# The first cross attention of a twelve-block decoder on one Trainium2 core: from pairs of tiles in three stages to single tiles in steps

## The chip, the cores and the metric

The program runs on one core of one Trainium2 chip, as one launch. The metric is device time in microseconds: the median of three runs before the change is 1753.9 us (1748.42 to 1759.35). TensorE (PE) multiplies and transposes, VectorE (DVE) and ScalarE (ACT) work on SBUF and PSUM, GpSimd (POOL) works on SBUF, SyncE (SP) issues the transfers. The engines run their own instruction streams in order and meet by semaphores.

## The reference

Twelve post-norm blocks are applied to x, 32 sequences of 64 tokens of width 128: an attention, a cross attention and a feed-forward network, four times, each as `x = layernorm(x + block(x))`. The change touches the second block only, a cross attention in two directions between x ("char") and the given context ("subword"), mixed by a gate:

```python
Q_char, K_sub, V_sub = x @ Wq_c.T + bq_c, ctx @ Wk_s.T + bk_s, ctx @ Wv_s.T + bv_s
char2sub = softmax(Q_char @ K_sub.T / sqrt(128)) @ V_sub
Q_sub, K_char, V_char = ctx @ Wq_s.T + bq_s, x @ Wk_c.T + bk_c, x @ Wv_c.T + bv_c
sub2char = softmax(Q_sub @ K_char.T / sqrt(128)) @ V_char
gate = sigmoid(concat(char2sub, sub2char) @ Wg.T + bg)
x = layernorm(x + gate * char2sub + (1 - gate) * sub2char)
```

The softmax runs over the 64 tokens of the same sequence. Everything is float32.

## The kernel before, in words

The 2048 tokens are 16 tiles of 128 tokens (two sequences each). A tile belongs to one of two streams (even tiles s = 0, odd tiles s = 1), and each stream has its own SBUF buffers and four PSUM banks (`ps[s]`), so two tiles at a time can be under work without sharing memory; a later tile of a stream reuses them. The state stays in SBUF (`state`), and so do the weights, which SP loaded long before. Blocks follow one another: each engine starts a block when all tiles of the one before are done (`tile_done`).

In the cross attention (phase `L0_CROSS`, functions `cross0_*`) a turn is a pair of tiles. `piped3` calls `body(tail, middle, front)` for every turn: the front pair is staged, transposed and projected, the middle pair (one turn older) is scored and soft-maxed, the tail pair (two turns older) is mixed, gated, added and normed. Each engine has its own body, and the order in the body is the order on the engine.

- POOL: for the front pair copies context and state into `cs` and `xs` (`stage_pool`, L324 and L327), after the middle's scores; for the tail the power of the variance (`norm_pool`, L347).
- PE: `mix` of tail 0, `project_values` and `score` of middle 0, then the same for stream 1; then `turn_x_pe` (L332) of the front and the transposes of the mixed heads (L1483); then `project` of front 0, the transpose of the weights (L1491), `gate_logits` of both tail tiles, `project` of front 1 and the other transpose. All other matmuls are recorded at the helper's line, L313. A float32 matmul shows as two matmul instructions, called passes here: `project` is 8 passes, `gate_logits` 6 (two of them the bias row), `mix` 4, `score` 8, and `project_values` 16, eight of which add the value bias as a product of a row of ones with the bias row (L1441). Turning the context needs no transposition (`ctxT` comes transposed).
- ACT: the copies of the values (L1521), of x transposed (L337), of the weights (L1511) and of the mixed heads (L1531) out of PSUM, the exponentials of the softmax (L1506) and of the gate (L1539).
- DVE: `normal_heads` (L1554, the division by the sum of weights), `shift` (L1563 and L1565, maximum and subtraction), `paths_diff` (L1579), `bias_qk` (L1571), `sums` (L1585 and L1589), `mix_paths` (L1594, L1598, L1602, L1606), then for the pair the sum with the state (L377), its statistics (L383, L386, L389) and the norm itself (L395). For most of these steps it takes both tiles of the pair one behind the other, with the next operation on the first tile only then.

The third driver is `by_tile_steps` (L279): the blocks with wide heads (`wide_f` and `wide_l1`) already run by it. It calls `step(tile)` once for each tile; in one step each engine does its pieces for tiles of different age, `tile(0)` the newest, `tile(k)` the one k steps older.

Of the kernel before, what the change touches and what calls it, by code (L numbers as in the profile page):

```python
# [32 lines left out]
P = 128  # L33
# [49 lines left out]
    "resid_ready": NARROW, "ln_bias": NARROW, "sums_ready": WIDE + (L0_CROSS,), "gate_exp": (L0_CROSS,), "gate_den": (L0_CROSS,), "gate_ready": (L0_CROSS,),  # L83
    "paths_diff": (L0_CROSS,), "diff_gated": (L0_CROSS,), "y_mixed": (L0_CROSS,),
# [32 lines left out]
def program(nc, packs, dram, out):  # L117

    with ExitStack() as ctx:
# [98 lines left out]
        vo_made, vo_kept = sem("vo_made"), sem("vo_kept")  # L218
        bias_made, bias_kept, values_blank = sem("bias_made"), sem("bias_kept"), sem("values_blank")
# [1183 lines left out]

        def cross0_pool(pool):
            def run(ph):
# [5 lines left out]
                def body(tail, middle, front):  # L1413
                    if front:
                        for s in STREAMS:
                            if middle:
                                middle.wait("scores_ready", s)
                            stage_pool(front, s, state, context=True)
                    if tail:
                        for s in STREAMS:  # L1420
                            norm_pool(tail, s)
                piped3(pool, (ph,), body)
            return run

        def cross0_tensor(pe):
            def run(ph):
                pe.wait_ge(loaded["x0"], 16)

                def project(t, s):
                    t.wait("xT_ready", s)  # L1430
                    for n, (name, src) in enumerate((("wq_c", xT[s]), ("wk_s", cs[s]), ("wq_s", cs[s]),
                                                     ("wk_c", xT[s]))):
                        last = mm(bank(s, 1, n * P, (n + 1) * P), part("x0", name), src[:, :])
                    last.then_inc(signal["projected"], 1)

                def project_values(t, s):
                    for way, (name, src) in enumerate((("wv_s", cs[s]), ("wv_c", xT[s]))):
                        for b in range(SEQS):
                            o = ps[s][way * S:(way + 1) * S, 0, (1 + b) * P:(2 + b) * P]
# [11 lines left out]

                def mix(t, s):
                    t.wait("values_ready", s, alone=True)
# [4 lines left out]
                    last.then_inc(signal["mixed"], 1)  # L1458

# [7 lines left out]
                def body(tail, middle, front):  # L1467
                    for s in STREAMS:
                        if tail:
                            mix(tail, s)  # L1470
                        if middle:
                            middle.wait("qk_ready", s)
                            project_values(middle, s)
                            score(middle, s)
                    for s in STREAMS:
                        if front:
                            if middle:
                                middle.wait("values_ready", s)
                            turn_x_pe(front, s)
                        if tail:  # L1480
                            tail.wait("heads_normal", s)
                            for way in range(2):
                                last = nc.tensor.transpose(bank(s, 3, (2 + way) * P, (3 + way) * P),  # L1483
                                                           both_mixed(s)[:, way * D:(way + 1) * D], ident)
                            last.then_inc(signal["heads_turned"], 1)
                    for s in STREAMS:
                        if front:
                            project(front, s)
                        if middle:
                            middle.wait("probs_ready", s)  # L1490
                            nc.tensor.transpose(bank(s, 2, P, 2 * P), both_probs(s), ident)\  # L1491
                                .then_inc(signal["probs_turned"], 1)
                        if tail and s == 0:
                            for o in STREAMS:
                                gate_logits(tail, o)
                    if tail:
                        for s in STREAMS:
                            tail.wait("gate_exp", s)
                piped3(pe, (ph,), body)
            return run  # L1500

        def cross0_scalar(act):
            def run(ph):
# [9 lines left out]
                def body(tail, middle, front):  # L1513
                    if middle:
                        for s in STREAMS:
                            middle.wait("v_projected", s)
                            if tail:
                                tail.wait("mixed", s)
                            for way in range(2):
                                rows = slice(way * S, (way + 1) * S)  # L1520
                                last = nc.scalar.copy(both_values(s)[rows, :, way, :],  # L1521
                                                      ps[s][rows, 0, P:3 * P].rearrange("p (b d) -> p b d", b=SEQS))
                            last.then_inc(signal["values_ready"], 1)
                        weights_exp(middle, 0)
                    if front:
                        for s in STREAMS:
                            turn_x_act(front, s, False)
                    if tail:
                        for s in STREAMS:
                            tail.wait("heads_turned", s)  # L1530
                            nc.scalar.copy(outT[s][:, :, :].rearrange("p w t -> p (w t)"), bank(s, 3, 2 * P, 4 * P))\  # L1531
                                .then_inc(signal["headsT_ready"], 1)
                    if middle:
                        weights_exp(middle, 1)
                        turned(middle, 0)
                    if tail:
                        for s in STREAMS:
                            tail.wait("y_ready", s)
                            nc.scalar.activation(gate[s][:, :], bank(s, 3, 0, P), ACT.Exp, scale=-1.0)\  # L1539
                                .then_inc(signal["gate_exp"], 1)  # L1540
                    if middle:
                        turned(middle, 1)
                piped3(act, (ph,), body)
            return run

        def cross0_vector(dve):
            def run(ph):
                dve.wait_ge(loaded["x0"], 16)
                dve.wait_ge(tile_done, 2 + 16 * ph)

                def normal_heads(t, s):
                    t.wait("mixed", s)
                    t.wait("sums_inverted", s)
                    nc.vector.tensor_tensor(both_mixed(s).rearrange("p (w d) -> p w d", w=2),  # L1554
                                            bank(s, 3, 0, 2 * D).rearrange("p (w d) -> p w d", w=2),
                                            inv_sum[s][:, 0:2].unsqueeze(2).broadcast_to([P, 2, D]), ALU.mult)\
                        .then_inc(signal["heads_normal"], 1)
# [11 lines left out]
                def bias_qk(t, s):  # L1569
                    t.wait("projected", s)  # L1570
                    nc.vector.tensor_tensor(both_qk(s).rearrange("p (n t) -> p n t", n=4),  # L1571
                                            bank(s, 1).rearrange("p (n t) -> p n t", n=4),
                                            part("x0", "bias").unsqueeze(2).broadcast_to([P, 4, P]), ALU.add)\
                        .then_inc(signal["qk_ready"], 1)

                def paths_diff(t):
                    for s in STREAMS:
                        t.wait("heads_normal", s)
                        nc.vector.tensor_tensor(heads_out[s][:, :], both_mixed(s)[:, 0:D], both_mixed(s)[:, D:2 * D],  # L1579
                                                ALU.subtract).then_inc(signal["paths_diff"], 1)  # L1580
# [1052 lines left out]
```

## Time and the profile before

| what | value |
|---|---|
| median of 3 runs | 1753.9 us |
| the profiled execution's own time | 1759.8 us |
| its span in the profile | 1757.8 us |
| first cross attention in that span | 132.7 to 262.7 us |
| mean granted TensorE clock over the span | 0.881 |
| PE, DVE, ACT, POOL busy over the span | 77%, 68%, 39%, 44% |

A busy share is over the whole span, though the blocks have different limits; only the stretch of the cross attention counts here. The clock is the share of 2.4 GHz that TensorE was granted; it has two levels, 1.0 and 0.5 of it.

### The profile page before, as it was taken

To read this page: it belongs to the slowest core of one execution; us is meant where nothing else is said; L and a number is where in the kernel's file an instruction comes from. 1 tells how busy PE (TensorE), PEld (TensorE's weight loads), DVE (VectorE), ACT (ScalarE), POOL (GpSimd) and SP (SyncE) were. 2 spreads that over 40 slices of the span, in tenths; PEclk is the share of its full clock that TensorE was granted. 3 is DMA by queue.
4 is the path that set the end of the run, shared out by engine and by line. 5 is a ranking of instruction groups with operands and counts; after the bars stand their busy time and mean duration, and the time that the engine had idled before them with its cause. 6 is when DMAs were issued, how large, how long until landed. Compare 5 with 4: busy or idle time off the path is not lost.

```text
span 1757.8 us, 41028 instructions
## 1 busy us (share of the span) xinstructions
PE 1351.2 (77%) x15494; PEld 930.9 (53%) x15509; DVE 1194.8 (68%) x2616; ACT 693.7 (39%) x1430; POOL 772.8 (44%) x918
## 2 busy tenths in 40 slices
PE   4979977887878877779998787755888771898830
PEld 2656744655746556546665455653555561565520
DVE  3983667894449975558897485534778723898867
ACT  1542324553335543324444354331555520455520
POOL 2551116772147742235553363524556514556610
PEclk9997888998879997979999898786999965999965
DMA  8000000000000000000000000112000013000000
GB/s 314 1 1 1 0 1 1 1 0 20 0 0 1 0 1 12 19 1 1 0 0 1 1 0 25 38 47 107 0 1 1 1 40 31 1 0 1 0 3 24
DMA packets 17872, 30.54 MB, mean 17 GB/s; under 512 B 4213, under 2 KB 14069, under 8 KB 17030
## 3 DMA queue, kind: packets, MB, share of 16 engines
q1 hardware_dynamic: 15878, 25.59, 4.2%
q0 software_dynamic: 1920, 3.94, 1.5%
q8 instruction: 50, 0.82, 0.2%
q14 instruction: 24, 0.20, 0.0%
HBM read 24.54 MB, written 4.98 MB: 17 GB/s over the span
## 4 chain that ended last, share of the span: by engine, by line
PE 48%; DVE 18%; issue 16%; POOL 11%; ACT 5%; DMA 1%; SPq 0%; POOLq 0%; DVEq 0%; ACTq 0%
PE ps L313 39%; DVE maxima L406 5%; PE ps L429 4%; DVE arena L408 3%; POOL inv_norm L828 3%; PE ps L763 3%; ACT arena L416 2%; DVE heads_out L705 2%; POOL arena L833 2%; POOL arena L493 2%; DVE sq_sum L967 1%; POOL arena L1744 1%; POOL rstd L347 1%; POOL xs L327 1%; PE ps L332 1%
## 5 line engine op out<-in xcount | busy, mean ns | idle before, releaser
L313 PE MATMUL ps<-arena 64*64 64x64 f32 (+5 forms) x7937 | 383.2, 279 | 34.7 <-DVE arena L1938 7.0
L313 PEld LDWEIGHTS ps<-arena 64*64 64x64 f32 (+4 forms) x7937 | 237.2, 133 | 163.4 <-issue 118.1
L493 POOL TENSOR_TENSOR arena<-arena,w_const 128x1024 f32<-128x1024 f32 x96 | 182.4, 1902 | 152.2 <-DVE arena L690 65.9
L406 DVE TENSOR_REDUCE maxima<-ps 128x16 f32<-128x1024 f32 (+1 forms) x144 | 158.5, 1101 | 58.1 <-PE ps L313 55.7
L416 ACT ACTIVATE arena<-arena 128x1024 f32<-128x1024 f32 (+1 forms) x144 | 138.6, 962 | 130.9 <-DVE arena L408 130.2
L429 PE MATMUL ps<-w_const,arena 128*128 128x128 f32 x1024 | 142.7, 281 | 38.2 <-ACT arena L416 33.4
L408 DVE TENSOR_TENSOR arena<-ps,maxima 128x1024 f32<-128x1024 f32 (+1 forms) x144 | 159.3, 1106 | 4.9
L828 POOL TENSOR_TENSOR inv_norm<-sq_floor,minus_half 128x16 f32<-128x16 f32 x32 | 121.7, 3805 | 78.7 <-DVE sq_floor L970 78.7
L347 POOL TENSOR_TENSOR rstd<-var_eps,minus_half 128x1 f32<-128x1 f32 x144 | 78.2, 558 | 170.4 <-DVE var_eps L389 145.9
L423 ACT COPY arena<-ps 128x1024 f32<-128x1024 f32 (+1 forms) x144 | 131.4, 912 | 50.5 <-PE ps L429 49.7
L429 PEld LDWEIGHTS ps<-w_const,arena 128*128 128x128 f32 x1024 | 114.8, 143 | 61.8 <-ACT arena L416 43.8
L705 DVE RECIPROCAL heads_out<-ps 128x128 f32<-128x128 f32 x96 | 91.5, 953 | 58.0 <-PE ps L313 57.2
L313 PE MATMUL ps<-w_fa,shT 128*64 128x256 f32 (+1 forms) x384 | 108.6, 504 | 12.4 <-ACT shT L342 7.2
L332 PE MATMUL ps<-w_const,xs 128*128 128x128 f32 x192 | 63.4, 336 | 52.0 <-POOL xs L327 50.7
L645 ACT COPY arena<-ps 64x128 f32<-64x128 f32 x192 | 49.3, 257 | 115.2 <-PE ps L313 114.1
L763 PE MATMUL ps<-w_const,arena 128*128 128x128 f32 x512 | 70.7, 283 | 26.1 <-POOL arena L833 21.8
L763 PEld LDWEIGHTS ps<-w_const,arena 128*128 128x128 f32 x512 | 58.1, 145 | 61.2 <-issue 39.7
L332 PEld LDWEIGHTS ps<-w_const,xs 128*128 128x128 f32 x192 | 28.5, 148 | 110.5 <-issue 57.6
L327 POOL COPY xs<-state 128x128 f32 (+1 forms) x144 | 57.9, 403 | 58.8 <-PE ps L313 52.8
L833 POOL TENSOR_TENSOR arena<-arena 128x1024 f32<-128x1024 f32 x32 | 75.2, 2349 | 7.9 <-DVE arena L794 7.9
L313 PEld LDWEIGHTS ps<-w_fa,shT 128*64 128x64 f32 (+1 forms) x384 | 41.4, 166 | 46.0 <-issue 33.5
L661 ACT ACTIVATE state<-total,ln_bias,rstd 128x128 f32 (+1 forms) x96 | 42.1, 486 | 56.7 <-POOL ln_bias L519 56.7
(295 smaller groups left out, 2725.6 us busy)
## 6 DMA issues: line engine op xcount, KB each, us to landing
experts<-in_pack_moe SPq DMA_DIRECT2D x2, 4180.0 KB, 19.5
w_fa<-in_pack_fa SPq DMA_DIRECT2D x2, 1024.0 KB, 10.8
moe_in<-state SPq DMA_DIRECT2D x2, 1024.0 KB, 5.3
w_a<-in_pack_a SPq DMA_DIRECT2D x1, 1824.0 KB, 17.0
moe_out<-arena SPq DMA_DIRECT2D x5, 256.0 KB, 2.3
w_fg<-in_pack_fg SPq DMA_DIRECT2D x2, 537.0 KB, 11.6
ctxT<-in_ctxT SPq DMA_DIRECT2D x1, 1024.0 KB, 7.0
out<-state SPq DMA_DIRECT2D x1, 1024.0 KB, 5.1
```

The costliest lines, as they stand in the source:

```text
L313: return nc.tensor.matmul(o, lhsT, rhs, start=start, stop=stop, skip_group_check=True)
L332: nc.tensor.transpose(bank(s, 0, 0, P), xs[s][:, :], ident).then_inc(signal["x_turned"], 1)
L406: nc.vector.reduce_max(mx, sc, X_AXIS).then_inc(signal["max_ready"], 1)
L408: nc.vector.tensor_tensor(probs(s)[:, 0:heads * S].rearrange("p (a h k) -> p a h k", a=2, h=half), sc, mx.unsqueeze(3).broadcast_to([P, 2, ...
L416: nc.scalar.activation(probs(s)[:, 0:n], probs(s)[:, 0:n], ACT.Exp, scale=scale)\
L423: nc.scalar.copy(probsT(s)[:, 0:n], pair(s, 2)[:, 0:n]).then_inc(signal["probsT_ready"], 1)
L429: last = nc.tensor.transpose(pair(s, 2)[:, j * P:(j + 1) * P], probs(s)[:, j * P:(j + 1) * P], ident)
L493: nc.gpsimd.tensor_tensor(keys_wide(s).rearrange("p (b h t) -> p b h t", b=SEQS, h=8), key8(s).rearrange("p (b t) -> p b t", b=SEQS).unsqu ...
L705: nc.vector.reciprocal(heads_out[s][:, :], bank(s, 1, P, 2 * P)).then_inc(signal["sums_inverted"], 1)
L763: last = nc.tensor.transpose(pair(s, first)[:, j * P:(j + 1) * P], source[:, j * P:(j + 1) * P], ident)
L828: nc.gpsimd.tensor_tensor(inv_norm[s][:, :], sq_floor[s][:, :], minus_half[:, :], ALU.pow)\
L833: nc.gpsimd.tensor_tensor(roped(s), roped(s), rope_swapped(s), ALU.add)\
```

## The change

The cross attention gets its own `step` on every engine and runs by `by_tile_steps` with depth 3 in place of `piped3`. Four pieces of work move or go. The bias products of `project_values` are left out: since the weights of a row sum to one after the division, the bias is added to the mixed heads. The two bias rows are spread over 128 partitions once, at the start of the block, by two products on PE and a copy by ACT, and `normal_heads` becomes two `scalar_tensor_tensor` operations of 128 columns on DVE (multiply by the inverse sum, add the bias). The difference of the paths and the new `residual` (state plus second path) are done by POOL. The last pass of the norm is done by ACT (`Identity` with scale and bias, as in the narrow blocks), for which POOL makes `ln_bias`. So DVE loses L1579, L1606 and L395.

```diff
 def cross0_pool(pool): def steps(ph):
+    def stage(t, s):
+        t.wait_before("v_projected", s)
+        stage_pool(t, s, state, context=True)
+    def norm_bias(t, s):
+        norm_pool(t, s)
+        t.wait("ln_rstd", s, alone=True)
+        nc.gpsimd.tensor_scalar(ln_bias[s], moments[s][:, 0:1], rstd[s][:, 0:1], -1.0, mult, mult)
+    def paths_difference(t, s):
+        t.wait_before("res_sum", s)
+        t.wait("heads_normal", s)
+        nc.gpsimd.tensor_tensor(heads_out[s], both_mixed(s)[:, 0:D], both_mixed(s)[:, D:2 * D], subtract)
+    def residual(t, s):
+        nc.gpsimd.tensor_tensor(cross_resid(s), tile_of(state, t, s), both_mixed(s)[:, D:2 * D], add)
+    step: stage(0); norm_bias(3); paths_difference(2), residual(2)
 def cross0_tensor(pe): def steps(ph):
+    pe.wait_ge(tile_done, 2 + 16 * ph)
+    for way, name in enumerate(("x0_bv_s", "x0_bv_c")):
+        last = mm(bank(0, 3, way * D, (way + 1) * D), ones_row[:, :], part("rows", name))
+    last.then_inc(x0_bias_made, 1)
+    pe.wait_ge(x0_bias_kept, 1)
     def project_values(t, s):
-            mm(o, src[:, b * S:(b + 1) * S], part("x0", name), stop=False)
-            last = mm(o, ones_row[:, 0:S], part("rows", "x0_b" + name[1:]), start=False)
+            last = mm(o, src[:, b * S:(b + 1) * S], part("x0", name))
     def score(t, s):
+        t.wait_before("probsT_ready", s)
+        t.wait("qk_ready", s, alone=True)
     def mix(t, s):
+        t.wait_before("gate_exp", s)
...
+    step: turn_x(0); turn_probs(1); project(0); mix(1); gate_logits(2); score(0); project_values(0); turn_mixed(1)
 def cross0_scalar(act): def steps(ph):
+    act.wait_ge(x0_bias_made, 1)
+    nc.scalar.copy(value_biases(), bank(0, 3, 0, 2 * D)).then_inc(x0_bias_kept, 1)
...
+    def norm(t, s):
+        t.wait("ln_bias", s)
+        nc.scalar.activation(tile_of(state, t, s), total[s], Identity, bias=ln_bias[s], scale=rstd[s])
+    step: turn_x_act(0); values(1), turned(1); mixed_turned(2); norm(3); gate_exp(2); weights_exp(0)
 def cross0_vector(dve): def steps(ph):
     def normal_heads(t, s):
-        nc.vector.tensor_tensor(both_mixed(s), bank(s, 3, 0, 2 * D), inv_sum[s] broadcast, mult)
+        for way in range(2):
+            nc.vector.scalar_tensor_tensor(out=both_mixed(s)[:, cols], in0=bank(s, 3)[:, cols],
+                scalar=inv_sum[s][:, way:way + 1], in1=value_biases()[:, cols], op0=mult, op1=add)
+    def gated_sum(t, s):
+        t.wait("gate_ready", s); t.wait("paths_diff", s)
+        nc.vector.tensor_tensor(heads_out[s], heads_out[s], gate[s], mult)
+        t.wait_last(s); t.wait("resid_ready", s); t.wait("diff_gated", s)
+        nc.vector.tensor_tensor(total[s], heads_out[s], cross_resid(s), add)
...
+    step: bias_qk(0); sums(1), normal_heads(1); shift(0); gate_inverse(2), gated_sum(2), statistics(2)
-    piped3(dve, (ph,), body)
+    cross0 = lambda ph: by_tile_steps(dve, ph, 3, cross0_steps(ph))
```

The number behind a piece of a step is the age of its tile in steps. `wait_before(name, s)` waits for that signal of the tile two steps older, which is the last user of the stream's buffers.

## Rows read from the trace of the kernel before

**Rows 1.** Windows: length, busy PE, PEld, DVE, ACT, POOL, PEclk, DMA share, GB/s.

```profile
132.70:262.70 130.00, 116.59 (x736) 78.99 (x736) 71.12 (x256) 33.53 (x114) 17.88 (x50) 0.82 0.00 0
132.70:154.80 22.10, 19.99 (x86) 13.49 (x86) 3.83 (x11) 3.35 (x12) 2.99 (x10) 0.50 0.00 1
...
181.60:195.00 13.40, 13.11 (x99) 8.90 (x98) 9.42 (x34) 4.42 (x15) 2.13 (x6) 1.00 0.00 0
195.00:208.40 13.40, 13.11 (x89) 9.42 (x86) 8.18 (x32) 3.89 (x13) 2.13 (x6) 0.87 0.00 0
...
```

**Rows 2.** Waits in the block: total us, times, longest us.

```profile
DVE arena L1571 <- PE ps L313: 33.3, 16, 6.9
```

**Rows 3.** The chain that ended last: start us, us, what.

```profile
134.46 0.85 PE ps L332 x2
...
189.68 0.33 PE ps L332
...
190.23 0.99 PE ps L313 x8
191.33 3.00 PE ps L313 x20
194.44 7.26 PE ps L313 x56
...
203.35 1.71 PE ps L313 x8
```

**Rows 4.** Timeline of the first block: value products without a bias row.

```profile
93.00 0.46 PE L313 MATMUL ps<-w_a,xT 128*64 128x64 f32 x8 [0.21 <-POOL arena L493]
...
93.39 0.61 PE L313 MATMUL ps<-causal,ident 128*128 128x512 bf16 x2
```

**Rows 5.** Groups by line and shape, DVE, 155 to 246 us: busy us, mean ns.

```profile
L1598 DVE RECIPROCAL gate<-gate 128x128 f32<-128x128 f32 x12 | 10.5, 921 | 0.0
L1571 DVE TENSOR_TENSOR arena<-ps,w_x 128x512 f32<-128x512 f32 x13 | 9.0, 692 | 23.2 <-PE ps L313 23.2
L1554 DVE TENSOR_TENSOR arena<-ps,inv_sum 128x256 f32<-128x256 f32 x14 | 5.9, 419 | 0.5
L395 DVE TENSOR_SCALAR state<-total,moments,rstd 128x128 f32 x12 | 4.2, 346 | 4.1 <-POOL rstd L347 4.1
...
```

**Rows 6.** Timeline of wide_l1: dependent operations of one tile on DVE.

```profile
825.18 0.29 DVE L1208 BATCH_NORM_STATS2 stats<-total 128x6 f32<-128x128 f32 x1
825.57 0.18 DVE L1210 BATCH_NORM_AGGREGATE moments<-stats 128x2 f32<-128x6 f32 x1
```

**Rows 7.** One line each in the narrow blocks, DVE and POOL: ns min/median/max.

```profile
L682 DVE SCALAR_TENSOR_TENSOR arena<-ps,w_a,w_const x64: 340/343/352, 25.1 to 113.3; 128x128 f32<-128x128 f32 x64
...
L502 POOL TENSOR_TENSOR arena<-state,arena x96: 445/456/479, 43.8 to 1682.3; 128x128 f32<-128x128 f32 x96
```

**Rows 8.** Timeline of the block's end: last scores, powers, division and norm.

```profile
242.22 0.45 PE L313 MATMUL ps<-arena 128*64 128x64 f32 x8
...
250.23 1.06 POOL L347 TENSOR_TENSOR rstd<-var_eps,minus_half 128x1 f32<-128x1 f32 x2 [9.19 <-DVE var_eps L389]
...
251.59 0.75 DVE L1554 TENSOR_TENSOR arena<-ps,inv_sum 128x256 f32<-128x256 f32 x2
...
262.33 0.35 DVE L395 TENSOR_SCALAR state<-total,moments,rstd 128x128 f32<-128x128 f32 x1 [0.17 <-POOL rstd L347]
```

**Rows 9.** Windows of wide_f and of the first feed-forward block behind it.

```profile
282.00:402.00 120.00, 104.11 (x1337) 71.30 (x1337) 108.37 (x162) 63.86 (x108) 90.88 (x42) 1.00 0.00 0
432.00:492.00 60.00, 50.05 (x321) 43.29 (x321) 26.28 (x111) 23.04 (x83) 10.30 (x26) 0.89 0.01 3
```

**Rows 10.** Timeline of wide_l1: DVE and POOL side by side; POOL's copy elsewhere.

```profile
832.70 1.85 DVE L808 TENSOR_TENSOR arena<-arena,inv_sum 128x1024 f32<-128x1024 f32 x1
...
833.41 1.28 POOL L327 COPY xs<-state 128x128 f32 x1
...
L327 POOL COPY xs<-state x144: 279/293/1286, 21.7 to 1665.5; 128x128 f32 x108, 128x128 f32<-128x128 f32 x36
```

More of the change, by code:

```diff
@@ L1411, in run @@
                     nc.gpsimd.memset(both_values(s), 0.0)
[L1413 to L1422, printed above, removed]
@@ L1425, in cross0_tensor, with step, steps, turn_x @@
+                def step(tile):
+                    for t, s in tile(0):
+                        stage(t, s)
+                    for t, s in tile(3):
+                        norm_bias(t, s)
+                    for t, s in tile(2):
+                        paths_difference(t, s)
+                        residual(t, s)
+                return step
+            return steps
         def cross0_tensor(pe):
-            def run(ph):
+            def steps(ph):
                 pe.wait_ge(loaded["x0"], 16)
+                pe.wait_ge(tile_done, 2 + 16 * ph)
[3 more added lines that the diff above has]
+                pe.wait_ge(x0_bias_kept, 1)
+                def turn_x(t, s):
+                    t.wait_before("values_ready", s)
+                    turn_x_pe(t, s)
@@ L1465, in gate_logits @@
                         .then_inc(signal["y_ready"], 1)
[L1467 to L1498, printed above, removed]
@@ L1499, in run, with step @@
-                piped3(pe, (ph,), body)
-            return run
-        def cross0_scalar(act):
-            def run(ph):
+                def step(tile):
+                    for t, s in tile(0):
+                        turn_x(t, s)
+                    for t, s in tile(1):
+                        turn_probs(t, s)
+                    for t, s in tile(0):
+                        project(t, s)
+                    for t, s in tile(1):
+                        mix(t, s)
+                    for t, s in tile(2):
+                        gate_logits(t, s)
+                    for t, s in tile(0):
+                        score(t, s)
+                    for t, s in tile(0):
+                        project_values(t, s)
+                    for t, s in tile(1):
+                        turn_mixed(t, s)
@@ new lines, in steps, with values @@
+                return step
+            return steps
+        def cross0_scalar(act):
+            def steps(ph):
+                act.wait_ge(x0_bias_made, 1)
+                nc.scalar.copy(value_biases(), bank(0, 3, 0, 2 * D)).then_inc(x0_bias_kept, 1)
+                def values(t, s):
+                    t.wait_before("mixed", s)
+                    t.wait("v_projected", s)
+                    for way in range(2):
+                        rows = slice(way * S, (way + 1) * S)
+                        last = nc.scalar.copy(both_values(s)[rows, :, way, :],
+                                              ps[s][rows, 0, P:3 * P].rearrange("p (b d) -> p b d", b=SEQS))
+                    last.then_inc(signal["values_ready"], 1)
@@ L1511, in turned @@
                     nc.scalar.copy(both_probsT(s), bank(s, 2, P, 2 * P)).then_inc(signal["probsT_ready"], 1)
[L1513 to L1542, printed above, removed]
@@ L1543, in run, with mixed_turned, gate_exp @@
-                piped3(act, (ph,), body)
-            return run
+                def mixed_turned(t, s):
+                    t.wait("heads_turned", s)
+                    nc.scalar.copy(outT[s][:, :, :].rearrange("p w t -> p (w t)"), bank(s, 3, 2 * P, 4 * P))\
+                        .then_inc(signal["headsT_ready"], 1)
+                def gate_exp(t, s):
+                    t.wait_before("diff_gated", s)
+                    t.wait("y_ready", s)
+                    nc.scalar.activation(gate[s][:, :], bank(s, 3, 0, P), ACT.Exp, scale=-1.0)\
+                        .then_inc(signal["gate_exp"], 1)
@@ new lines, in norm, with step @@
+                def norm(t, s):
+                    t.wait("ln_bias", s)
+                    nc.scalar.activation(tile_of(state, t, s), total[s][:, :], ACT.Identity,
+                                         bias=ln_bias[s][:, 0:1], scale=rstd[s][:, 0:1]).then_inc(tile_done, 1)
+                def step(tile):
+                    for t, s in tile(0):
+                        turn_x_act(t, s, False)
+                    for t, s in tile(1):
+                        values(t, s)
+                        turned(t, s)
+                    for t, s in tile(2):
+                        mixed_turned(t, s)
+                    for t, s in tile(3):
+                        norm(t, s)
+                    for t, s in tile(2):
+                        gate_exp(t, s)
+                    for t, s in tile(0):
+                        weights_exp(t, s)
@@ L1546, in cross0_vector, with steps, bias_qk @@
+                return step
+            return steps
         def cross0_vector(dve):
-            def run(ph):
+            def steps(ph):
                 dve.wait_ge(loaded["x0"], 16)
                 dve.wait_ge(tile_done, 2 + 16 * ph)
[L1551 to L1557, printed above, removed]
+                dve.wait_ge(x0_bias_kept, 1)
+                def bias_qk(t, s):
+                    t.wait("projected", s)
+                    nc.vector.tensor_tensor(both_qk(s).rearrange("p (n t) -> p n t", n=4),
+                                            bank(s, 1).rearrange("p (n t) -> p n t", n=4),
+                                            part("x0", "bias").unsqueeze(2).broadcast_to([P, 4, P]), ALU.add)\
+                        .then_inc(signal["qk_ready"], 1)
@@ L1626, in run, with sums @@
-                piped3(dve, (ph,), body)
-            return run
+                def sums(t, s):
+                    t.wait("probs_ready", s)
+                    nc.vector.reduce_sum(sq_sum[s][:, 0:2], both_probs(s).rearrange("p (w k) -> p w k", w=2),
+                                         X_AXIS).then_inc(signal["sums_ready"], 1)
+                    t.wait("sums_ready", s)
+                    nc.vector.reciprocal(inv_sum[s][:, 0:2], sq_sum[s][:, 0:2]).then_inc(signal["sums_inverted"], 1)
@@ new lines, in normal_heads @@
+                def normal_heads(t, s):
+                    t.wait("mixed", s)
+                    t.wait("sums_inverted", s)
+                    for way in range(2):
+                        cols = slice(way * D, (way + 1) * D)
+                        last = nc.vector.scalar_tensor_tensor(
+                            out=both_mixed(s)[:, cols], in0=bank(s, 3)[:, cols], scalar=inv_sum[s][:, way:way + 1],
+                            in1=value_biases()[:, cols], op0=ALU.mult, op1=ALU.add)
+                    last.then_inc(signal["heads_normal"], 1)
@@ new lines, in statistics @@
+                def statistics(t, s):
+                    t.wait("res_sum", s)
+                    nc.vector.bn_stats(stats[s][:, :], total[s][:, :]).then_inc(signal["ln_stats"], 1)
+                    t.wait("ln_stats", s, alone=True)
+                    nc.vector.bn_aggr(moments[s][:, :], stats[s][:, :]).then_inc(signal["ln_mean"], 1)
+                    t.wait("ln_mean", s)
+                    nc.vector.tensor_scalar(var_eps[s][:, :], moments[s][:, 1:2], EPS, None, ALU.add)\
+                        .then_inc(signal["ln_var"], 1)
@@ new lines, in step @@
+                def step(tile):
+                    for t, s in tile(0):
+                        bias_qk(t, s)
+                    for t, s in tile(1):
+                        sums(t, s)
+                        normal_heads(t, s)
+                    for t, s in tile(0):
+                        shift(t, s)
+                    for t, s in tile(2):
+                        gate_inverse(t, s)
+                        gated_sum(t, s)
+                        statistics(t, s)
+                return step
@@ L1632, in carver @@
+            return steps
         def carver():
```

110 lines of the change are left out of this document (48 added, 62 removed).

## The prediction

> **What bounds the kernel now.** I first read the windows for the block alone, since only it changes. The reader is to see 130.0 us, PE busy 116.6 of them, DVE 71.1, ACT 33.5, POOL 17.9, and a granted clock of 0.82 [rows 1]. So PE bounds this block, unlike a glance at DVE's long bodies would suggest. The stretches inside differ: the first 22.1 us run at clock 0.50, the lower level (1.2 GHz), with PE busy for 20.0; later turns (two tiles) take 13.4 us with PE busy 13.1 of 13.4, some at 1.00 and some at 0.87 [rows 1]. Of the six turns from 154.8 us on, three had such a dip. The waits say the same from the other side: DVE waits 33.3 us in all for PE before the biases of queries and keys [rows 2], and nothing long is waited for by PE in the middle of the block. Last the chain, which is nearly all PE: one turn is project 0.99, then 3.00 for the gates of both tiles and the other project, then 7.26 for 56 passes of mix, values and scores [rows 3]. Those 7.26 us are more than half of a turn, and 16 of the 56 passes are value-bias rows: that is where the change cuts PE's work.
>
> **PE, part by part.** Per tile 7.26 / 2 = 3.63 us hold 4 passes of mix, 16 of values, 8 of scores. What eight value passes cost without bias rows between them is seen in the first block: 8 passes of 64 columns follow one another in 0.39 us, start to start [rows 4]; for 128 columns that is 0.78. Scores have the same 8 x 64 columns, 0.39. The mix has 4 x 256 columns, 0.78 one behind the other or 0.39 if its two halves of the array work together. So the 16 value passes now take 2.5 to 2.9, about 0.17 a pass against 0.10 at the pace of rows 4. Removing eight gives 1.2 to 1.4 if that slow pace stays, 1.7 to 2.1 if the rest runs at the pace of rows 4. I take 1.9, since the passes left are of that row's kind (64 weight columns, no one-row product in between): 6.7 - 1.9 = 4.8 us a tile.
>
> The new order adds a wait on PE: project(0) follows its own transposition with only turn_probs(1) between; before, the transposes of the other stream and of the mixed heads stood there. A transposition is 0.33 [rows 3], ACT's copy I take as as much again, less some 0.2 for turn_probs: 0.4 (0 to 0.7). All of PE's step is queued behind it. Score(0) waits for DVE's bias_qk, 0.69 [rows 5]; mix(1) and gate_logits(2) stand before it, some 1.4 us, and cover it. PE then has 5.2 us a step.
>
> **DVE.** The sum of durations per tile now: bias_qk 0.69, reciprocal 0.92, division 0.42, norm 0.35 [rows 5], nine operations of up to 128 columns at 0.29 and three small ones at 0.18 (as the two of [rows 6]): 5.5. After it: division becomes 2 x 0.34 (L682, a like operation on PSUM, [rows 7]), norm, difference and one sum go: 0.69 + 0.92 + 0.68 + 7 x 0.29 + 3 x 0.18 = 4.9. Before, though, it showed only 9.42 / 2 = 4.7 busy [rows 1], since operations of two tiles overlap at their ends; now each follows another of the same tile, and a dependent one starts 0.03 to 0.1 late (0.39 after the start of one of 0.29, [rows 6]). I leave 4.9 and add 0.2, because shift(0) comes before the gate in DVE's order and has to wait for the scores: 5.1 a step.
>
> **POOL, ACT, SP.** POOL gets two operations of 0.46 [rows 7] and a tiny one per tile, against 17.9 us busy of 130 [rows 1]; hidden while it ends before DVE's gated_sum, which comes last but three on DVE. ACT gets one pass like L395. Its wait for ln_bias stands before gate_exp(2) and weights_exp(0) of its queue: DVE's statistics of the step before, POOL's power (two in 1.06, [rows 8]) and ln_bias, the pass and gate_exp end about 1.9 us into DVE's next step, and DVE asks for the gate after bias, sums, division and shift, 2.4 us in. If that 0.5 of cover goes, each step pays what is missing. Every `wait_before` looks two steps back, over 10 us, and costs nothing. No transfer is issued, moved or awaited in the block. The bias products and copy at the start run beside POOL's clearing and staging, 0 (up to 1 us).
>
> **The step.** PE 5.2 and DVE 5.1 are nearly even and wait for each other. The nearest row for two full engines under the same driver is wide_f: DVE busy 108.4 of 120 us [rows 9], 90%. So 4.9 / 0.90 = 5.4 us a tile (4.8 to 5.9: no waits, or the slow pace of the values). In a stretch at the lower clock, project takes 1.71 for 0.99 [rows 3]; if all of PE's 4.8 grew so it would be 8.3, but the short passes grow less: 7.6 (to 8.7).
>
> **The sum** for the block, on the profiled execution (1759.8 us, 5.9 above the median of 1753.9):
> - lead until the first transposition, at 134.46 before [rows 3]: 1.8, as before.
> - first three tiles at the lower clock, as the block starts now [rows 1]: 4.5 + 6.8 + 7.6, as gate and mix are missing at first: 19 (14 to 20).
> - thirteen tiles: 13 x 5.4 = 70.2. Dips as often as now, three of 4.3 us: each loses 4.3 x (1 - 5.4 / 7.6) = 1.2, together 4.
> - the end: before, from the last scores at 242.2 to 262.7, 20.5 us, because the last but one pair's whole tail (to 251.6) stands on DVE before the last division; from that division on 11.1 [rows 8]. With one tile instead of a pair the second reciprocal and some 0.2 for eight other operations go (2.5), and no second gate stands in front (0.6): 8.0; from scores to mix 2.5. Together 10.5 (9.5 to 11.5).
>
> 1.8 + 19 + 70.2 + 4 + 10.5 = 105.5 against 130.0: 24.5 less, of which 10 at the end and the rest in the turns. The profiled execution would take 1735, the median 1753.9 - 24.5 = 1729.4, say 1729. Its own range, 1720 to 1736.
>
> **Rivals.**
> - *PE stays at the lower clock through the block.* PE now waits in each step, and what lifted the clock at 154.8 us may not come. For it: 22.1 us at 0.50 although PE was busy 20.0 of them [rows 1]; the feed-forward block at 0.89 with PE busy 50.1 of 60. Against: wide_f, same driver, waits in every step, 1.00 for 120 us with PE busy 104.1 [rows 9]. Price: 1.8 + 20 + 13 x 7.6 + 11.5 = 132, and up to 137 at 8.0 a step: 1756 to 1761, slower than before. It decides from (130 - 1.8 - 20 - 11.5) / 13 = 7.4 us a step. The Trainium skill, TensorE: Matmul & The Clock Gate, section Loop structure matters more than you think, says that the loop nest decides whether the array stays at its higher clock, dense work keeping it and waits between products losing it; by it this rival is likelier than I put it, and wide_f does not bear that out.
> - *Half the steps at the lower clock*: 13 x 6.5 = 84.5 in place of 74.2: 14 saved, 1740.
> - *POOL and DVE block one another.* In wide_l1 a DVE product of two SBUF tensors takes 1.85 us, and POOL's copy beside it 1.28 where the usual one takes 0.29; both end at about 834.6 [rows 10]. Here gated_sum is two such DVE operations, and POOL has more to read. If each meets a POOL operation of 0.46, a step is 0.9 longer: 13 x 0.9 = 12, 1741. The Trainium skill, SBUF — State Buffer, section Who interferes with whom, gives this as an exclusive lock between a DVE operation with two SBUF inputs and a POOL operation that reads SBUF; the rows agree. Against it: POOL's sums must be done before gated_sum ends, and its next staging fits before it.
> - *The steps hand over in a ring*: PE waits for DVE and DVE for PE in turn, as the scores lie behind bias_qk and the shift behind the scores, and a step stays at 6.7. Only the end is gained: 1744.
> - *More than forecast*: higher clock from the first tiles and no waits: 1.8 + 14 + 13 x 4.8 + 9.5 = 88, 42 less: 1712.
>
> **Chances.** Forecast 0.50, more than forecast 0.14, half the steps slow 0.15, POOL against DVE 0.08, ring 0.06, lower clock throughout 0.07. The likeliest gives 1729. From 1710 to 1750 everything is held but the lower clock and half of the best case. A measurement here can tell about 1% (17.5 us): faster than 1736.4 are forecast, best case and about a third of the two at 1740, 0.72; slower than 1771.4 only the lower clock with more besides, 0.02; the rest within 1%, 0.26.
>
> **What would show it.** In the changed profile: thirteen bias_qk in the middle 5.4 us apart; the eight value passes in about 0.8 us without gaps (1.5 would be the slow pace); scores to the last norm in 10.5 us; PE no longer busy all of a step, with 0.4 in front of project; DVE busy near nine tenths; a clock of at least 0.9 after the first 20 us; the block at 105 us and all others as before. Steps over 7 us at clock 0.5, POOL operations longer than 0.46 beside gated_sum, or DVE and PE both idle for over a fifth of a step would make it wrong, each in favour of its rival.

## The result and the profile after

The changed kernel takes 1723.9 us in the median of ten runs (1719.3 to 1726.2), the kernel before, beside it, 1758.4: a ratio of 0.9817, with a 95% interval of 0.9796 to 0.9837. The forecast was 1729 in a range of 1710 to 1750. The profiled execution fell from 1759.8 to 1730.8 us. Its block, from POOL's first clearing to the first staging of the block behind it, went from 130.0 us to 97.9, where 105.5 was forecast. Behind it, between the table loads of the first two feed-forward blocks, 3.2 us came back with the same work (424.0 to 659.3 us before, 393.1 to 631.6 after, at a granted clock of 0.91 and 0.89). The first of these blocks alone, from its first staging to that of the block behind it, takes 68.7 us (clock 0.94) to 77.9 us (0.81) in the profiles of this document, always with the same work. So a few microseconds between the times of two kernels below cannot be put down to the cross attention; its steps and its own length can.

The windows of the changed kernel come first: length, then busy PE, PEld, DVE, ACT, POOL with counts, PEclk, DMA share, GB/s. They answer to [rows 1].

```profile
132.60:230.50 97.90, 78.41 (x612) 54.10 (x612) 71.55 (x224) 38.39 (x130) 34.84 (x98) 0.90 0.00 1
132.60:144.00 11.40, 9.43 (x53) 7.08 (x54) 2.48 (x7) 2.11 (x7) 2.46 (x8) 0.50 0.00 1
...
176.00:192.00 16.00, 13.86 (x117) 9.71 (x117) 13.54 (x43) 7.41 (x27) 6.33 (x18) 1.00 0.00 0
```

PE is busy for 78.4 us where it was for 116.6; DVE for 71.6, as before. The lower clock lasts 11.4 us instead of 22.1, and from 144 to 222 us no dip follows; then it falls to 0.50 for the gate of the last tile, as in the kernel before (there from about 247 us). In the middle PE and DVE are both near seven eighths.

Which of them sets the step is told by the waits (total us, times, longest us), beside [rows 2], and by the chain, beside [rows 3]:

```profile
ACT state L1573 <- POOL ln_bias L1427: 37.0, 16, 3.9
...
DVE arena L1601 <- PE ps L314: 11.9, 3, 7.0
```

```profile
178.36 0.08 DVE arena L1601
...
183.43 0.11 DVE arena L1601
...
184.04 0.29 DVE sq_sum L1618
...
184.62 0.61 DVE arena L1628 x2
185.23 0.21 DVE maxima L1610
...
185.96 0.96 DVE gate L1638
...
188.46 0.23 issue
188.69 0.07 DVEq L296
...
188.81 0.08 DVE arena L1601
```

DVE's wait for PE before the biases fell from 33.3 us to 11.9, most of it one wait of 7.0 at the start. The chain, nearly all PE before, now runs through DVE alone: a step goes from bias_qk at 178.36 to bias_qk at 183.43, by way of sums, division, shift and gate. The steps are 5.07 and 5.38 long in turn, 5.23 in the mean; the loop (L296) takes two steps a round, and at its turn, just ahead of 188.81, DVE's own queue stands for some 0.4. The long wait that stays, ACT's for ln_bias, is that of an engine with time to spare.

The value products on PE (timeline: start us, duration us), beside [rows 4]:

```profile
148.59 0.28 PE L314 MATMUL ps<-w_x,cs 128*64 128x128 f32 x1
...
149.18 0.44 PE L1506 MATMUL ps<-w_const,arena 128*128 128x128 f32 x2
...
174.01 0.28 PE L314 MATMUL ps<-w_x,cs 128*64 128x128 f32 x1
174.05 0.29 PE L314 MATMUL ps<-w_x,xT 128*64 128x128 f32 x1
174.13 0.27 PE L314 MATMUL ps<-w_x,cs 128*64 128x128 f32 x1
...
174.40 0.27 PE L314 MATMUL ps<-w_x,xT 128*64 128x128 f32 x1
...
176.51 0.61 PE L314 MATMUL ps<-cs,w_x 128*128 128x128 f32 x4
176.96 0.39 PE L314 MATMUL ps<-xT,w_x 128*128 128x128 f32 x2
```

Eight passes start within 0.39 us, 0.04 to 0.08 apart; each shows 0.27 to 0.29, so several are under way at once, those on cs and those on xT in turn. In the program the four on cs stand ahead of the four on xT, and the two write different halves of the partitions of `ps`. On one source the passes are about 0.11 apart (174.01, 174.13), as are those of `project` with 128 weight columns (four from 176.51 to 176.96): so the two halves run side by side. Where nothing is waited for, the next product starts 0.59 after the first of the eight (148.59 to 149.18).

DVE's groups by line and shape, 144 to 220 us (busy us, mean ns; idle before them), beside [rows 5]:

```profile
L1638 DVE RECIPROCAL gate<-gate 128x128 f32<-128x128 f32 x14 | 13.3, 953 | 0.5
...
L1635 DVE TENSOR_SCALAR gate<-gate 128x128 f32<-128x128 f32 x14 | 3.3, 237 | 0.0
```

The means of one tile's operations add up to 4.81 us. The gate's first pass (L1635) never waits in this stretch, although ACT's norm pass stands ahead of its exponential.

Last the end of the block (timeline), beside [rows 8]:

```profile
215.57 0.45 PE L314 MATMUL ps<-arena 128*64 128x64 f32 x8
...
217.27 0.95 DVE L1638 RECIPROCAL gate<-gate 128x128 f32<-128x128 f32 x1
...
219.81 0.28 DVE L1618 TENSOR_REDUCE sq_sum<-arena 128x2 f32<-128x128 f32 x1
...
220.40 0.61 DVE L1628 SCALAR_TENSOR_TENSOR arena<-ps,inv_sum,arena 128x128 f32<-128x128 f32 x2
...
225.43 0.49 ACT L1573 ACTIVATE state<-total,ln_bias,rstd 128x128 f32<-128x128 f32 x1 [3.53 <-POOL ln_bias L1427]
...
225.83 0.26 ACT L1568 ACTIVATE gate<-ps 128x128 f32<-128x128 f32 x1
...
226.12 0.23 DVE L1635 TENSOR_SCALAR gate<-gate 128x128 f32<-128x128 f32 x1 [1.79 <-ACT gate L1568]
...
229.99 0.49 ACT L1573 ACTIVATE state<-total,ln_bias,rstd 128x128 f32<-128x128 f32 x1 [3.90 <-POOL ln_bias L1427]
```

From the last scores to the end of the last norm are 14.9 us, where 10.5 was forecast. Between the scores and the last division (220.40) stand the gate, sum and statistics of a tile two back on DVE, 217.0 to 219.8. Then the last gate (226.12) waits 1.79 us for ACT, whose exponential stands behind the norm of the tile before.

### The profile page after: what moved, and what is told of

Its sections match the earlier page's. It is cut to its first block, busy times and chain, and to the rows that moved or that the text cites. A ratio compares the mean times of both kernels' runs of the same rounds, so it can differ in the third digit from the quotient of the medians.

```text
span 1728.9 us, 40909 instructions
## 1 busy us (share of the span) xinstructions
PE 1315.2 (76%) x15370; PEld 909.8 (53%) x15385; DVE 1195.2 (69%) x2584; ACT 698.5 (40%) x1447; POOL 791.0 (46%) x966
## 4 chain that ended last, share of the span: by engine, by line
PE 43%; DVE 21%; issue 16%; POOL 11%; ACT 5%; DMA 1%; SPq 1%; POOLq 0%; DVEq 0%; ACTq 0%
PE ps L314 35%; DVE maxima L407 5%; PE ps L430 4%; DVE arena L409 3%; POOL inv_norm L829 3%; PE ps L764 3%; ACT arena L417 2%; POOL arena L494 2%; POOL arena L834 2%; DVE heads_out L706 2%; DVE sq_sum L968 1%; POOL rstd L348 1%; POOL arena L1790 1%; DVE gate L1638 1%; DVE row_sum L799 1%
```

## The experiments

All ratios are to the kernel before, with their 95% intervals. Steps are the distances between starts of bias_qk; the block is measured as above.

**The steps alone.** The order by single tiles stays, the bias rows go back to PE (the division is one operation again, and the spreading of the rows at the start is left out):

```diff
-    last = mm(ps[s][way * S:(way + 1) * S, 0, ...], src[:, b * S:(b + 1) * S], part("x0", name))
+    o = ps[s][way * S:(way + 1) * S, 0, ...]
+    mm(o, src[:, b * S:(b + 1) * S], part("x0", name), stop=False)
+    last = mm(o, ones_row[:, 0:S], part("rows", f"x0_b{name[1:]}"), start=False)
```

> The whole change, but the value biases stay as one-row products on PE and the division is one DVE operation without a bias, as before. Theory (PE bounded the block by the value products, 3.0 us a tile with the bias rows and 0.44 without): PE's step grows from 5.2 to about 7.1 us, the block from 98 to 118-128 us, the kernel 1744-1756 us, and the low clock at the start lasts as long as before. Rival (the order by single tiles brings the gain, and PE has room for the rows): step at most 5.6, block at most 104 us, kernel under 1730 us.

It took 1751.4 us, 0.9975 (0.9944 to 1.0007): no gain that can be told. Steps 6.80, block 126.7 us. The chain from 170 to 190 us:

```profile
by line: PE ps L313 87.7%; PE ps L1502 5.5%; ACT xT L337 4.1%; issue 2.4%; PE ps L332 1.8%
...
170.28 0.27 ACT xT L337
170.55 0.14 issue
170.69 5.88 PE ps L313 x42
```

and, from the timeline, the values with their rows, up to the next work on PE:

```profile
173.66 0.38 PE L313 MATMUL ps<-w_x,cs 128*64 128x128 f32 x2
173.98 0.43 PE L313 MATMUL ps<-w_rows,ones_row 1*64 1x128 f32 x2
...
176.50 0.44 PE L1502 MATMUL ps<-w_const,arena 128*128 128x128 f32 x2
```

PE sets the step, and 2.84 us of it (173.66 to 176.50) are the values and their rows, 0.36 for two passes. The only break is the wait for the copy of the input's transposition, 0.27 + 0.14: the 0.4 in front of project that the prediction put there. The clock stayed low for some 15 us, not as long as before, then was 1.00 without a dip until the last tile (about 245 us).

**The biases alone.** The kernel before, its pairs kept; DVE adds the value biases with the division:

```diff
-    mm(o, src[:, b * S:(b + 1) * S], part("x0", name), stop=False)
-    last = mm(o, ones_row[:, 0:S], part("rows", f"x0_b{name[1:]}"), start=False)
+    last = mm(o, src[:, b * S:(b + 1) * S], part("x0", name))
...
+    nc.vector.scalar_tensor_tensor(out=both_mixed(s)[:, cols], in0=bank(s, 3)[:, cols],
+        scalar=inv_sum[s][:, way:way + 1], in1=value_biases()[:, cols], op0=ALU.mult, op1=ALU.add)
```

> The kernel before, in turns of two tiles, with only the value biases moved from PE to the division on DVE. Theory (PE bounds the turn, 13.4 us, and loses 2 x 2.6): PE needs 8.2, DVE 9.4 + 0.4, so a turn takes 10 to 11 us and the block 106 to 112, the kernel 1733-1739 us; the rest of the gain needs the order by single tiles. Rival (a turn of pairs is set by its hand-overs): turn 12.5 or more, block over 122, kernel 1750 or more.

1748.9 us, 0.9960 (0.9937 to 0.9983). The block fell to 118.7 us, but by its start alone (the lower clock ended after some 8 us): a turn of two tiles took 13.9 us, not 10 to 11, and the stretch from the last scores to the end grew from 20.5 to 27.0. PE's work was cut, and PE waited instead. The waits from 160 to 218 us, and windows at the gap of one turn and over 40 us:

```profile
POOL rstd L348 <- DVE var_eps L390: 47.6, 4, 12.3
...
PE ps L333 <- POOL xs L328: 15.1, 4, 3.8
```

```profile
182.00:184.00 2.00, 0.00 (x0) 0.00 (x0) 1.99 (x12) 0.57 (x2) 0.00 (x0) 1.00 0.00 0
...
188.00:190.00 2.00, 2.00 (x12) 2.00 (x11) 0.44 (x3) 0.66 (x3) 0.00 (x0) 0.50 0.00 0
...
160.00:200.00 40.00, 26.78 (x225) 22.39 (x223) 25.66 (x96) 11.46 (x39) 6.21 (x18) 0.88 0.00 0
```

In every turn PE stands 3.8 us before the next transposition, since POOL's staging is queued behind the power of the pair before, which waits for DVE's statistics. Behind that gap the clock is at its lower level for some microseconds. Neither engine is full: PE is busy for 26.8 and DVE for 25.7 of 40 us.

**That wait taken out.** The same kernel, with POOL staging three turns ahead before it does the power:

```diff
-    body: stage(turn + 2) after scores(turn + 1); norms(turn)
+    stage(turn + 3) after scores(turn + 2); norms(turn)
```

> The kernel before with the value biases added by DVE (as in the run of that part alone, whose turn was 13.9 us and block 118.7), and with POOL's order changed: the inputs of the turn three ahead are staged before the statistics' power of the tail, instead of behind it. Theory: in that run PE waits 3.8 us a turn for POOL's staging, which stands behind a wait for DVE's statistics, and the clock falls behind that gap; with the staging first the gap goes, and the turn falls to 10 to 11.5 us, the block to 98 to 106 us. Rival: the order by pairs has other hand-overs of the same size behind this one (DVE's tail now waits for POOL's power, which stands behind the staging); then the turn stays at 12.5 us or above and the block above 110 us.

1752.4 us, 0.9961 (0.9943 to 0.9979); a turn took 13.8 to 14.1 us, one of them 16.8 (there the clock was at 0.50 for some 13 us), the block 121.2. The theory that one queue's order cost the gain fell. The gap moved: waits from 160 to 218 us, the 40 us as above, and the chain across one gap.

```profile
PE ps L1499 <- DVE arena L1575: 16.4, 4, 4.5
```

```profile
160.00:200.00 40.00, 29.15 (x217) 23.85 (x215) 25.19 (x92) 10.87 (x36) 6.57 (x18) 0.78 0.00 0
```

```profile
180.19 0.35 POOL xs L328
180.54 1.54 issue
...
182.64 0.56 POOL rstd L348
...
183.22 0.05 DVE state L396
...
184.17 0.34 DVE arena L1575
...
185.61 0.69 PE ps L1499 x2
```

PE now waits 4.5 us for the division, which stands on DVE behind the norm, which waits for the power, which waits for statistics at the end of DVE's own turn. By pairs, the whole tail of a pair lies between two turns of PE; moving one link only changes the name of the wait. (The clock is lower too, 0.78, so that not all of a turn's length is the wait.)

**The sums back on DVE.** The changed kernel with difference and residual on DVE:

```diff
-    nc.gpsimd.tensor_tensor(heads_out[s][:, :], both_mixed(s)[:, 0:D], ..., ALU.subtract)
+    nc.vector.tensor_tensor(heads_out[s][:, :], both_mixed(s)[:, 0:D], ..., ALU.subtract)
```

(the residual likewise, both just ahead of the gate).

> The whole change, but the difference of the paths and the residual are done by DVE ahead of the gate. Theory (DVE sets the step of 5.2 us): two operations more on one tile, 0.5 to 0.6 us a step, block 98 to 105-108 us, kernel 7 to 10 us slower than the change. Rival (POOL and DVE block one another, or the wait for POOL's sums sets the step): block the same or shorter, 98 us or less.

1732.4 us, 0.9865 (0.9841 to 0.9889); block 104.2 us; steps 5.37 and 5.75 in turn, with two of 6.1 and 6.4 where the clock is at 0.50 for some 3 us (0.91 over 160 to 200 us):

```profile
161.00:164.00 3.00, 3.00 (x14) 2.02 (x14) 2.66 (x8) 0.54 (x2) 0.55 (x1) 0.50 0.00 0
```

Two operations of 0.28 and 0.29 us more on DVE lengthen the usual step by 0.33 (0.5 to 0.6 were expected): work on DVE is work on the path, though some of it fills gaps.

**The norm back on DVE.** The last pass as DVE's, with mean and power, no ln_bias:

```diff
-    ACT: norm(3) with scale=rstd, bias=ln_bias
+    nc.vector.tensor_scalar(tile_of(state, t, s), total[s][:, :], moments[s][:, 0:1],
+                            rstd[s][:, 0:1], ALU.subtract, ALU.mult)
```

> The whole change, but the last pass of the norm is done by DVE (between the division and the shift) and POOL makes no ln_bias. Theory (DVE sets the step; ACT's wait for ln_bias costs only at the end, 2.3 us): 0.25 to 0.35 us a step, 4 to 5 us, less 2.3 at the end, block 99 to 101 us. Rival (the pass on ACT, ahead of the gate's exponential, delays the gate in every step): block 96 us or less.

1725.3 us, 0.9822 (0.9805 to 0.9840): not to be told from the change itself. Steps 5.20 and 5.62 in turn (0.18 longer in the mean, for an operation of 0.35), the end 1.1 us shorter, the block 98.7. ACT's pass is worth 2 us in the steps and costs half of it at the end.

**The gate ahead of the norm on ACT.**

```diff
-    for t, s in tile(3): norm(t, s)
     for t, s in tile(2): gate_exp(t, s)
+    for t, s in tile(3): norm(t, s)
```

> The changed kernel with ACT's gate exponential of a tile put ahead of the last norm pass of the tile before it, nothing else. Theory: the gate exponential stands behind the norm on ACT only to its cost in the last two tiles, where nothing is left for DVE to do meanwhile; in the middle DVE has work and the 2.3 us that its gate pass waits for ACT cost nothing. Then the steps stay at 5.2 us (5.1 to 5.4), the stretch from the last bias_qk to the last norm gets 1 to 2.5 us shorter (from 15.8), and the block comes to 95 to 97 us of 97.9: 1720 to 1723 against a changed kernel at 1723.9. Rival: the gate's wait is a part of every step, since every step hands over from PE by ACT to DVE: then the steps fall below 5.0 us and the block to 93 us or less. Third: the norm, put later, holds back POOL's or ACT's next work, and the block is at 98 or above.

1718.8 us, 0.9779 (0.9751 to 0.9808): 5.1 less than the changed kernel, which is more than the block shows, and the intervals overlap. Steps unchanged (5.06 and 5.39), the end 0.9 us shorter, the block 96.9: in the middle the wait was covered, as the first theory had it, at the low end of its size. The last gate came 1.2 us earlier against its bias_qk, and 0.2 was lost again one operation on (timeline):

```profile
223.43 0.45 POOL L1437 TENSOR_TENSOR arena<-state,arena 128x128 f32<-128x128 f32 x1
223.57 0.46 DVE L1643 TENSOR_TENSOR heads_out<-heads_out,gate 128x128 f32<-128x128 f32 x1
```

L1643 took 0.46 beside POOL's sum; in the changed kernel, where the two never met, it took 0.291 to 0.294 in all sixteen.

**Less work on DVE.** The sigmoid as half of one plus a tanh, so that two DVE operations take the place of four:

```diff
-    nc.scalar.activation(gate[s][:, :], bank(s, 3, 0, P), ACT.Exp, scale=-1.0)
+    nc.scalar.activation(gate[s][:, :], bank(s, 3, 0, P), ACT.Tanh, scale=0.5)
...
+    nc.vector.scalar_tensor_tensor(out=heads_out[s][:, :], in0=gate[s][:, :], scalar=1.0,
+                                   in1=heads_out[s][:, :], op0=ALU.add, op1=ALU.mult)
...
+    nc.vector.scalar_tensor_tensor(out=total[s][:, :], in0=heads_out[s][:, :], scalar=0.5,
+                                   in1=cross_resid(s), op0=ALU.mult, op1=ALU.add)
```

> The changed kernel with the gate's sigmoid written as half of one plus a tanh: ACT forms the tanh, and two DVE operations with two steps each take the place of the four (plus one, reciprocal, product, sum). Theory: DVE sets the step of 5.23 us; it loses the pass of plus one and the reciprocal, about 0.3 and 0.95 us, so that its work falls to about 4.0 us, and PE's work of some 4.5 us becomes the bound: steps of 4.5 to 4.8 us, the block at 87 to 91 us of 97.9, the time at 1713 to 1718. Rival: the step is set by the ring of hand-overs among PE, ACT and DVE for one tile; then two passes less shorten only the last tile's chain, the steps stay above 5.1 us and the block at 96 us or above. Third: ACT has to load a table for each of its functions tanh and exp in turn, and the step goes above 6 us.

1717.0 us (1702.2 to 1724.0), 0.9738 (0.9694 to 0.9781). Steps 4.57, block 86.9: 11.0 less than in the changed kernel, of which the time shows 6.9. The chain from 165 to 200 us, and 40 us of windows:

```profile
by line: PE ps L314 71.2%; DVE maxima L1610 6.9%; DVE arena L1612 6.9%; PE ps L1491 6.6%; ACT arena L1553 6.4%; issue 3.0%
...
173.60 3.17 PE ps L314 x26
...
176.79 0.30 DVE maxima L1610
...
177.44 0.32 ACT arena L1553
```

```profile
160.00:200.00 40.00, 38.97 (x339) 27.52 (x339) 29.34 (x106) 21.80 (x69) 18.95 (x54) 1.00 0.00 1
```

With DVE relieved, PE is busy for 39.0 of 40 us, and the path runs through PE and one softmax. So DVE did set the step of 5.23, and PE's own step is just below 4.6.

**Both of the last two.**

> Both: the tanh in place of the four gate passes, and the gate's function ahead of the norm on ACT. Theory: the gains stand in different places (the step, and the end of the block) and add: the block at 85 to 89 us, the time at 1711 to 1717, below the changed kernel's 1723.9 by more than the measurement's uncertainty. Rival: once DVE no longer sets the step, the order on ACT no longer matters, and it is as the kernel with the tanh alone, within 1 us in the block.

1711.1 us (1700.5 to 1719.5), 0.9742 (0.9716 to 0.9769): faster than the changed kernel, whose interval it does not touch. But the gains do not add: steps 4.57, the end as with the tanh alone (12.6 us from the last bias_qk in both), the block 86.1 against 86.9, of which the second step (4.12 against 4.89) is nearly all; there the lower clock lasted 11.5 us from the block's start, with the tanh alone 13.7. The rival was right: once DVE does not set the pace, ACT's order hardly matters. Against the tanh alone the intervals overlap.

## Why the prediction came near, and where its terms were off

The likeliest case held: the time fell by shorter steps and a shorter end, as it named. Its 105.5 us for the block were 7.6 too many, by four terms. Three were too large, by 12.1 together, and one too small, by 4.4; and the 24.5 saved were counted from 1753.9, while 34.5 were saved from 1758.4. That 1729 came so near to 1723.9 is in part luck, as misses of opposite sign partly cancel:
- **Three tiles at the lower clock, 19 us: 13.1.** From the start of the block to the last scores are 82.9 us; less 1.8 for the lead and 13 steps of 5.23, 13.1 stay. The prediction took the 20 us at 0.50 from before as given; here they ended after 11.4. From the first transposition on, the first three tiles took 5.39, 5.09 and 4.66 us, where 4.5, 6.8 and 7.6 were put: the third ran at 1.00, and the second, for most of its time at 0.50, came out shorter than priced. This is the largest miss in the gain's favour (5.9). What ended the lower clock earlier was not isolated. It lasted 10.6 to 13.7 us in the five other kernels by single steps without bias rows, some 15 with them, some 7 and 8 with pairs and no bias rows, so the rows on PE go with the longer stretch, but the orders differ at the start as well.
- **Dips, 4 us: 0.** None came between 144 and 222 us, and none in the steps with bias rows. But the order by single tiles does not go without them by itself: with the sums back on DVE the clock fell three times, for some 3 us each. With pairs and no bias rows the dips came behind PE's waits. The Trainium skill, TensorE: Matmul & The Clock Gate, section Loop structure matters more than you think, has a long wait for DMA ahead of each product take the clock down. The pairs without bias rows fit that (0.50 behind a gap of 3.8 us, though for POOL); the kernel before does not, as its three dips came in turns in which PE was busy for 13.1 to 13.3 of 13.4 us. What brings a dip stays open. Its price was off as well: a clock of 0.87 over 13.4 us is 3.5 us at 0.50, not 4.3. In the changed kernel the short gaps of the steps (PE busy 13.86 of 16) left the clock at 1.00, so the rival of the lower clock throughout did not come.
- **Thirteen steps at 5.4: 5.23.** DVE's sum was 4.9 and measured 4.81, its step 5.1 and measured 5.23. PE's term is the one that failed. The eight value passes were priced at 0.78 us, by scaling the 0.39 of [rows 4] by columns. They took 0.59 to the next product's start. Their pace was scaled rightly (the eight starts of [rows 4] span 0.24 us, those here 0.39). But the 0.39 of [rows 4] holds another 0.15 between the last start and that of the next product, which has 128 weight columns, and that part does not grow with the columns: here it is 0.20 ahead of a transposition, and 0.05 in the pairs without bias rows, where the scores, with 64 weight columns too, follow. With the rows the values filled 2.84, so the cut is 2.25, beyond the bounds of 1.2 to 2.1, and PE's work by that sum is 4.45 where 4.8 was put. The two kernels whose steps PE sets agree: 6.80 with the rows, 4.57 with the tanh, its waits included, not 5.2. So the two engines are not nearly even, DVE alone sets the pace, and the tenth left for two full engines was too much (4.81 of 5.23 is 92%). The wait of 0.4 in front of project was right in the steps with bias rows, which PE sets; in the change itself PE shows 0.2 there. That the step came out only 0.17 off is luck in part: the tenth was allowed for two engines that wait for each other, and what DVE leaves unused alone, at its starts and the loop's turn, is nearly as much.
- **The end, 10.5 us: 14.9.** The prediction counted the last tile's own chain and took it that a single tile has nothing in front. Twice it has: a tile's gate, sum and statistics on DVE before the last sums (217.0 to 219.8), and again the next one's, with its norm on ACT, before the last gate. Turning ACT's order gave 0.9 of the 4.4 back; most of the rest is DVE's work on earlier tiles, by the timeline; it was not tried alone.

Of the other rivals, POOL and DVE did not meet in the change itself: POOL's difference (L1433) takes 0.453 to 0.458 us in all sixteen tiles, its sum 0.452 to 0.463. With the gate put first they met once, and L1643 paid 0.17 us of the 0.31 in which both ran. The Trainium skill, SBUF — State Buffer, section Who interferes with whom, has a DVE operation with two SBUF inputs contend with a POOL operation that reads SBUF; that one row fits.

The ring of hand-overs is real, but it belongs to the pairs: it held the turn at 13.9 us when PE's work was cut, and the single steps are what opens it: with either DVE's sums or its norm put back they stay at 5.6 and 5.4 us, far from 13.9 for two. That is why the two halves of the change save 3.3 and 11.3 us of the block alone, the latter at its start, and 32.1 together.

## What to carry to other kernels

Cutting work on the bounding engine pays only if the order lets the engine use it: with pairs the removed products came back as a wait, and moving that wait from one queue to another left the turn as it was. So price a removal and the order it lives in together, and expect that half of such a change may show nothing. At a pipeline's end, count what earlier tiles still have on each queue, not only the last tile's chain; and when the bound has moved, as here to DVE, look for operations there that another form of the same function does without.

## What was not expected of the hardware

Eight passes of 64 weight columns, four on one source and then four on another in the program, started in turn, 0.05 us apart in the mean at full clock, though each shows 0.27 to 0.29. The two halves of the output, each at the 0.11 of a full-width pass, ran side by side. With one-row products between them nothing ran side by side: the passes started in the program's order, and sixteen took 2.84 us, 0.18 each. And the clock's lower level after the block's start lasted 22.1 us with pairs and bias rows, some 15 with single steps and bias rows, 10.6 to 13.7 and 7 to 8 without the rows: longer where one-row products stood among nearly the same work.
